# Half 1's attention and router sooner, GpSimd's root first, 60 unread products ahead of half 0's rows, in a four-layer Flamingo block

## The edit

Line numbers of the changed kernel are a few higher. Its parts:

- TensorE: 60 unread products instead of 36 ahead of half 0's pieces, and two ahead of each of four groups within them; `router_x((2, 3))` goes from behind the third piece's transposes to ahead of the first piece's products, `router(1)` from behind the fourth to ahead of the second. The fourth group of router transposes has a bank of its own, which the similarity of half 0's later rows used before, so it waits for that to be read. `symmetric(0, 0)` goes ahead of half 1's first piece; 6 and 24 unread products instead of 10 and 14 follow the pieces.
- VectorE: `similarity_rows(1)` ahead of the masks, `attend(1)` directly behind them, other counts of `find`; moments of a tile beside the mix of the next (`rows_mixed`); half 1's `lows`, `top_find` and `top_weigh` one step earlier in the loop; `final(1)` in two steps.
- ScalarE: `softmax_rows(1)` ahead of `load_rows(0)`, `router_rows(1)`, `norm_rows` and `router_exp(1)` earlier; `load_rows(1)` ahead of `high_half(4)`; `weigh_rows` behind half 1's first transposed pieces; `high_half(6)` behind `mix_rows(0)`; the first silu ahead of `prep_weights(0)`.
- GpSimd: `rsqrt(4)` directly behind `add_rows`, `rsqrt(5)` ahead of `low_half(6)`, `gather(1)` ahead of `low_half(7)`.
- SP: in `load_spares` all 15 register loads ahead of the wait for the masks and of the copies.

```diff
-        ps_xr = [bank[1], bank[3], bank[1], bank[1]]
+        ps_xr = [bank[1], bank[3], bank[1], bank[7]]
...
                 sp.wait_ge(owner_set, h + 1)
+                owner = [sp.value_load(spare_e[0:1, h, j:j + 1], min_val=0, max_val=E0 - 1) for j in range(SPARE)]
                 sp.wait_ge(mask_ready, MB)
-                for j in range(SPARE):
-                    e = sp.value_load(spare_e[0:1, h, j:j + 1], min_val=0, max_val=E0 - 1)
+                for j, e in enumerate(owner):
...
-            for q in range(4, 7):
-                low_half(q)
             rsqrt(4, HT)
+            low_half(4)
+            low_half(5)
+            rsqrt(5, HT)
+            low_half(6)
+            gather(1)
             low_half(7)
-            rsqrt(5, HT)
-            gather(1)
...
+            softmax_rows(1)
             load_rows(0)
-            softmax_rows(1)
             routed_rows(0, 0)
             routed_rows(0, 1)
+            router_rows(1)
             expert_rows(0, 0)
...
+            load_rows(1)
             high_half(4)
             high_half(5)
-            load_rows(1)
-            weigh_rows(0, 1, 2, 3)
             routed_rows(1, 0)
             routed_rows(1, 1)
+            weigh_rows(0, 1)
             expert_rows(1, 0)
+            weigh_rows(2, 3)
...
+            silu_step(0, 1, I1)
             prep_weights(0)
-            silu_step(0, 1, I1)
...
-                if n == 27:
+                if n == 26:
                     prep_rows(1)
-                if n == 30:
+                if n == 29:
                     top_rows(1)
...
-                        pe.wait_ge(xnt_copied, 3)
+                        pe.wait_ge(sim_used, HT)
...
+                    if isinstance(n, int) and n == 2 * NS - 1 and k == HT // 2 - 1:
+                        last.then_inc(bank_done, 1)
...
-            keep_busy(36, bank[0][:, :])
+            keep_busy(60, bank[0][:, :])
             routed_x(0, 0)
             routed_x(0, 1)
+            keep_busy(2, bank[0][:, :])
+            router_x((2, 3))
             experts(0, 0)
             routed_x(0, 2)
+            keep_busy(2, bank[0][:, :])
+            router(1)
             experts(0, 1)
...
+            symmetric(0, 0)
             experts(1, 0)
...
-            keep_busy(10, bank[0][:, :])
-            symmetric(0, 0)
+            keep_busy(6, bank[0][:, :])
             symmetric(0, 1)
-            keep_busy(14, bank[0][:, :])
+            keep_busy(24, bank[0][:, :])
...
+                for t in tiles:
+                    rows_mix(h, t)
+                    done[t] = rows_mark[0]
+                    if t > tiles[0]:
+                        steps.need(done[t - 1])
+                        done[t - 1] = steps(moments(X[:, t - 1, :], t - 1))
...
-            find(2)
+            find(5)
             assign_spares(0)
...
+            similarity_rows(1)
             for m in range(2, MB):
                 mask_weights(m)
-            similarity_rows(1)
+            attend(1)
             weights_of_rows(0)
-            find(4)
-            attend(1)
-            find(3)
+            find(2)
             attended(1)
-            find(6)
+            find(7)
             choose(1)
...
+            find(2)
             rows_affine(0)
-            rows_mix(0)
-            rows_moments(0)
+            rows_mixed(0)
...
-                dve.wait_ge(down_ready, (h + 1) * NS)
+                dve.wait_ge(bank_done, 1) if h else dve.wait_ge(down_ready, NS)
                 for k in range(HT):
                     t = HT * h + k
+                    if h and k == HT // 2:
+                        dve.wait_ge(down_ready, 2 * NS)
...
-                if n == 27:
+                if n == 26:
                     lows(1)
+                if n == 29:
+                    top_find(1)
                 if n == 30:
-                    top_find(1)
-                if n == 31:
                     top_weigh(1)
```

30 lines of the change are left out of this document (22 added, 8 removed).

## The computation

```python
# 1: normalised rows against the context, softmax over 256
kv  = ctx @ W_k.T + b_k
sim = (einsum(layernorm(x), kv) @ kv.T) * 256**-0.5
x  += tanh(g0) * softmax(layernorm(sim) * gamma + beta)
# 2: top-1 of 32 experts, weights = ternary(weight) * mask[e]
logits = layernorm(x) @ router_w.T ; e = argmax(logits)
x  += tanh(g1) * (layernorm(x) @ (ternary * scale * mask[e]).T) * max(softmax(logits))
# 3: context similarity, its 76 largest of 256 per row kept
sim = (ctx @ Wq.T) (ctx @ Wk.T).T / 16
A   = sigmoid(sim) * (sim >= 76th largest of the row)
x  += tanh(g2) * ((1 - s) * layernorm(x) + s * (A + A.T) / 2)
# 4: top-8 of 64 experts and a shared expert, silu-gated
x  += tanh(g3) * (sum_e W[n, e] * down_e(silu(gate_e(y)) * up_e(y)) + shared(y)),  y = layernorm(x)
```

## Baseline

| | |
|---|---|
| device time, median of 3 runs | 409.98 us (407.95 to 410.47) |
| the profiled execution's own time | 406.02 us |
| its span, first to last instruction | 404.3 us |
| mean granted TensorE clock | 0.947 |
| busy: TensorE | 358.7 us (89%) |
| busy: VectorE | 272.6 us (67%) |
| busy: ScalarE | 181.1 us (45%) |
| busy: GpSimd | 163.0 us (40%) |

### Profiler output for the unedited kernel

One profiled execution on the slowest core, in us unless ns is written; L12 is line 12 of the kernel. 1 busy time (PEld: TensorE's weight loads), 2 busy tenths in 40 slices (PEclk: granted clock), 3 DMA queues, 4 the chain that ended last, 5 costly groups with the idle time before them and its releaser, 6 DMA issues. The chain is left out here.

```text
span 404.3 us, 7694 instructions
## 1 busy us (share of the span) xinstructions
PE 358.7 (89%) x2419; PEld 217.4 (54%) x2419; DVE 272.6 (67%) x711; ACT 181.1 (45%) x354; POOL 163.0 (40%) x180
## 2 busy tenths in 40 slices
PE   8987928643977899999899999969999999999995
PEld 2755426312644365546466666645665656656563
DVE  3999896999376585999784484557555555555454
ACT  3477736624744446544645446533323233332331
POOL 6937542437551349978699677220000000000000
PEclk9996967785999899999999999999999999999999
DMA  7899964686701444445355442004121221212211
GB/s 186 139 258 218 197 208 149 221 263 217 233 17 51 128 137 131 130 131 195 132 190 174 159 153 73 25 29 146 61 78 58 72 71 58 78 56 74 77 53 52
DMA packets 50346, 51.31 MB, mean 127 GB/s; under 512 B 6732, under 2 KB 41484, under 8 KB 50318
## 3 DMA queue, kind: packets, MB, share of 16 engines
q1 hardware_dynamic: 34430, 38.08, 30.0%
q0 software_dynamic: 9216, 6.29, 9.1%
q10 hardware_dynamic: 6672, 6.59, 5.1%
HBM read 44.13 MB, written 7.08 MB: 127 GB/s over the span
## 5 line engine op out<-in xcount | busy, mean ns | idle before, releaser
L1047 PE MATMUL bank<-early,gu 128*128 128x512 f16 x768 | 177.7, 381 | 3.0 <-DVE arena L1608 3.0
L1047 PEld LDWEIGHTS bank<-early,gu 128*128 128x128 f16 (+1 forms) x768 | 75.0, 98 | 83.0 <-issue 4.4
L499 ACT ACTIVATE arena<-arena 128x512 f16<-128x512 f32 (+1 forms) x66 | 41.6, 631 | 134.6 <-DVE arena L1624 133.8
L1074 PE MATMUL bank<-dp,arena 128*128 128x256 f16 (+1 forms) x768 | 94.2, 273 | 1.1 <-POOL arena L457 0.7
L1074 PEld LDWEIGHTS bank<-dp,arena 128*128 128x128 f16 x768 | 74.7, 98 | 23.5 <-POOL arena L457 2.7
L1608 DVE TENSOR_TENSOR arena<-arena,bank 128x512 f32<-128x512 f32 x64 | 43.9, 686 | 56.7 <-PE bank L1047 40.2
L457 POOL TENSOR_TENSOR arena<-arena 128x512 f16<-128x512 f32 (+1 forms) x33 | 38.3, 1161 | 51.1 <-ACT arena L499 51.1
L1624 DVE TENSOR_TENSOR arena<-arena,early 128x512 f32<-128x512 f32 x64 | 48.4, 756 | 7.5 <-DVE arena L1608 2.7
L740 ACT ACTIVATE arena<-bank 128x512 f32<-128x512 f32 (+1 forms) x66 | 38.7, 588 | 17.5 <-PE bank L1047 17.4
L406 POOL TENSOR_TENSOR gu<-stage,gu 128x512 f16<-128x512 f32 x32 | 39.0, 1219 | 7.4 <-ACT dp L499 7.4
L1634 DVE TENSOR_TENSOR arena<-arena 128x512 f16<-128x512 f32 (+1 forms) x33 | 22.8, 691 | 24.5 <-ACT arena L499 24.5
(11 more groups left out here) (184 smaller groups left out, 368.6 us busy)
## 6 DMA issues: line engine op xcount, KB each, us to landing
early<-token_weights SPq DMA_DIRECT2D x126, 128.0 KB, 2.9
stage<-in_gu_t SPq DMA_DIRECT2D x32, 256.0 KB
gu<-in_masks_t POOLq DMA_DIRECT2D x16, 256.0 KB, 22.5
stage<-in_dp_t SPq DMA_DIRECT2D x32, 128.0 KB
expert_rows<-arena ACTq DMA_DIRECT2D x12, 256.0 KB
dp<-gu SPq DMA_DIRECT2D x22, 128.0 KB, 2.3
routed_rows<-arena SPq DMA_DIRECT2D x1, 1536.0 KB, 17.5
arena<-routed_rows ACTq DMA_DIRECT2D x3, 512.0 KB, 5.1
```

Of the source, the lines that this page charges most:

```text
L499: return nc.scalar.activation(dst, src, ACT.Copy, scale=scale)
L1047: last = mm(dst[:, :], w, x16[:, h, b, c, :], start=(k == 0), stop=(k == 3 * C - 1))
L1074: last = mm(dst, inter16[0:m, s, a, k * P:(k + 1) * P], w, start=(q is None and j == 0 and k % 2 == 0), stop=True, skip_group_check=True)
```

## A guess before measuring

Time taken as the pair loop's start (133.40), the TensorE-bound loop and single waits, with VectorE's chain deciding the start. Gains 11.2 + 0.8 + 3.2 + 0.75 = 15.95 us, median 409.98 to 394.0; range 390.5 to 401.0.

## Measured

Run time went down by 3.9%.

| | before | after | ratio, 95% interval |
|---|---|---|---|
| median, first comparison | 410.23 us | 394.55 us (392.77 to 398.76) | 0.961 [0.954, 0.968] |
| median, second comparison | 411.15 us | 396.32 us (393.86 to 398.21) | 0.968 [0.962, 0.974] |
| profiled execution | 406.02 us | 392.77 us (clock 0.974) | |

The forecast was 394.0 us, between 390.5 and 401.0. The medians fell by 15.7 and 14.8 us, the profiled execution by 13.25 (forecast 15.95).

The account below looks back on a forecast made before the run.

Parts of the forecast that it names:

- Half 1's choice, 65.3: VectorE, half 1's router: the 3.68 us wait for logits goes and the choice comes at 65.3, 5.6 us earlier.
- The root first, mix factors at 101.4: GpSimd takes the root when asked for; VectorE's mix factors come at 101.4 instead of 111.4, 10.0 us earlier.
- Normalised rows at 107.1, transposes at 107.9: Half 0: mix factors to normalised rows 5.7 us instead of 6.9; TensorE's transposes 11.2 us earlier than 119.08.
- The experts' chain stays below: Scatter, load, pieces, gather, add: last added rows at 94, hidden behind VectorE's chain with some 2.5 us left.
- rival B: The experts' chain decides and the mix waits for ScalarE: gain 11 to 14 us, 396 to 399; chance 0.14.
- SP's copies: SP's spare-expert copies at 0.55 us each after hoisted loads, half 0's from 56.8 to 65.1; no term, thinnest cover.
- rival A: SP's copies, not its loads, take 1.24 us; TensorE and VectorE wait: gain 4.5, 405.5, mild 398 to 402; chance 0.12.
- The unread products: TensorE ahead of half 0's rows: 60 take 13.2 us; without their cover, low clock costs some 4 us, 1.8 beside VectorE.
- C: Rival: unread products run at the low clock, slower by 4.3 us, 414.3; chance 0.03.
- Silu sooner, 0.8: ScalarE's table load moves into its wait, third pair starts sooner: 0.8 us, with 0 to 1.4 possibly lost to clock.
- Preparation one pair earlier, 3.2 at a price of 0 to 0.7: Pair loop: TensorE's 3.20 us wait for half 1's token weights at 267.35 goes; price 0 to 0.7, taken as 0.
- The last update in two steps, 0.75: Kernel end: two of VectorE's four updates start at half the last products; last update and store 0.75 us earlier.

Follow-up runs that it names:

- the memsets: Kernel after plus eight unread VectorE memsets (3.02 us) behind half 1's choice: 397.75 us, 0.977; choice to half 0's normalised-row transposes grew by 2.90 us.
- the loads-between run: Kernel after with SP's register load again right ahead of each of the fifteen spare-expert copies: 401.59 us, 0.978.
- the last pair: The run of four edits (60 unread products), 392.09 us, and the same with 36 and no groups of 2, 392.62 us; both 0.958.
- the preparation-late run: Kernel after with half 1's preparation one pair later in the loop, where it stood before: 397.82 us, 0.969.
- The run of four edits: Kernel after with GpSimd low halves reordered, two threshold steps moved into the loop, final(0) sooner, four unread products in each of two TensorE idle times: 392.09 us, 0.958.
- the GpSimd memsets: Kernel after plus eight unread GpSimd memsets (2.92 us) between half 0's gathered rows and their addition: 394.96 us, 0.970.
- the root-alone run: Kernel before with only GpSimd's root ahead of low halves 4 to 6 and ScalarE's high halves 6 behind half 0's mixing: 408.97 us, 1.004.
- the gather-first run: Kernel after with GpSimd's gather of half 1 ahead of low halves 6 instead of behind them: 396.54 us, 0.963.
- the fewer-unread: Kernel after with 36 instead of 60 unread products ahead of half 0's rows and no groups of 2: 392.90 us, 0.959.
- root-late run: Kernel after with low halves 4 to 6 ahead of GpSimd's root and ScalarE's high halves 6 ahead of the last spare rows: 395.38 us, 0.972.

## Looking back

### Why the prediction was right, point by point

- **Half 1's choice, 65.3.** Measured 65.02, logits at 63.0 (63.5). VectorE's work from there is on the path one to one, as the memsets show, so these 5.9 us carry over. That the figure fits to 0.3 us is luck: the runs with the same lists up to there give 65.00 to 68.26.
- **The root first, mix factors at 101.4.** They were complete at 101.40. That this counted was the context: alone it is worth nothing, and without it the kernel after loses 3.06.
- **Normalised rows at 107.1, transposes at 107.9.** The first normalisation started at 106.85, but the transposes came at 108.71. The step that failed is the use of 1.46 us for the four normalisations: before they lay beside indirect transfers, now beside two subtractions on GpSimd, and they take 1.01 more. The trace of before held the sign, in half 1's four normalisations, which take 3.06 us beside GpSimd's subtractions:

```profile
236.99 3.06 DVE L1283 TENSOR_SCALAR XN<-X,mv,rstd 128x256 f32<-128x256 f32 x4 [0.31 <-POOL rstd L399]
```

- **The experts' chain stays below.** Last added rows at 93.24 (94), with 4.2 us to spare (2.5); rival B is out by the GpSimd memsets.
- **SP's copies.** The fifteen took 11.12, 0.74 each, not the 0.55 taken: most stand 0.65 apart, and one issue, at 64.48, took 1.81. The last one's issue ends at 68.23, not 65.1. TensorE waited 0.41 and 1.45 us for half 0's and half 1's copies (at 69.99 and 95.93), and VectorE not at all. The cover was thin, and the loads-between run shows its price, 6.8 us, in the way of rival A. "No term" was right only because this part of the change is in it.
- **The unread products.** 60 took 13.12 (13.2), so C is out; its own sum has a slip, since 60 products at twice 0.22 end at 69.3, not 68.5. The worth was overrated: without them I expected some 4 us less 1.8 beside VectorE. Measured are 0.25 and 1.1 in (b), since VectorE takes the logits late enough at either clock, and the medians show no gain (392.90 without them, 394.55 and 396.32 with them; 392.62 and 392.09 in the last pair).
- **Silu sooner, 0.8.** From the transposes to the first down product it is 0.77 less (17.71 against 18.48), but that is no proof: the same program needs 19.39 us in the other profile, 0.91 more than before, by the clock of the third pair (3.67 and 5.27 us, granted 0.74 and 0.51). The bound of 1.4 for the clock was too small. The spread from run to run, which the prediction took from the Trainium skill, "TensorE: Matmul & The Clock Gate", Part 1, and which no row then showed, is in these runs.
- **Preparation one pair earlier, 3.2 at a price of 0 to 0.7.** The 3.2 went, as the preparation-late run confirms. The price was 1.06: `final(0)` stands on VectorE behind the weighting of half 1's first step, which waits for token weights, and the down product waits for it. Before, the wait of 3.20 hid that. The run of four edits, where `final(0)` stands one step sooner, has no such wait.
- **The last update in two steps, 0.75.** From the last down product's end to VectorE's end it was 1.70 and is 1.05; from that product's start (398.64 and 386.03) to the span's end it was 5.66 and is 4.97: 0.69.

So the profiled execution's shortfall against 15.95, 2.7 us, is in the main the normalisations (0.8), the new loop wait (0.69) and `final(0)` (1.06). The first median came within 0.6 us of the forecast all the same (the second is 2.3 above). That is luck: both medians fell by more than the profiled execution did, where the forecast carries its gain over as it is.

The wait of 0.69 at 180.87 ends with VectorE's product that starts at 180.05. Ahead of this stands a threshold step of the search,

```profile
179.23 0.90 DVE L1238 SCALAR_TENSOR_TENSOR SIM<-SIM,t,XN 128x256 f32<-128x256 f32 x1
```

while before the same product follows the mix factors at once, and the threshold step comes 3.3 us behind it (190.36 and 193.65). The search is two steps further there than before, by the other counts of `find`. That this makes the wait is read from the trace; no run tested it. What makes a pause of 5.37 us on ScalarE before its copy of half 0's last piece (77.79) stayed open. It lies in the experts' chain, which had time to spare.

One reading of the prediction is loose: of the seven slices that it gives as 5, 6 and 7 in the earlier trace rows, one is a 9 and one an 8.

### What to carry to other kernels

A wait in a profile names what came last, not what it is worth: the wait of 5.91 us for the root was worth 0 alone and 3 us beside the other edits, and a copy loop that VectorE never waited for before costs 6.8 us once the work behind it comes sooner. Follow a late transfer through the queue of every engine that waits for it, down to the small instruction at its end that another engine needs. When work is moved, look at what runs on the neighbouring engine at the new place: here a short VectorE instruction ends only with the GpSimd subtraction that it meets.

### What the runs showed of the hardware that was not expected

VectorE's tensor-with-scalar instructions (TENSOR_SCALAR in the rows) that start while GpSimd makes a low half (a subtraction of 128 x 256 or 128 x 512 numbers) last until that subtraction ends. In the root-alone run the mix factor's first instruction ran from 104.89 to 106.02, and GpSimd's subtraction ended at 105.99; in the run of four edits 103.93 and 103.91; in the gather-first run 118.89 and 118.86. These are 128 x 4 numbers. In the kernel after, the first two of the four normalisations, 128 x 256 each, met a subtraction each:

```profile
106.85 1.13 DVE L1292 TENSOR_SCALAR XN<-X,mv,rstd 128x256 f32<-128x256 f32 x1
107.91 0.75 DVE L1292 TENSOR_SCALAR XN<-X,mv,rstd 128x256 f32<-128x256 f32 x1
```

```profile
107.80 0.71 POOL L408 TENSOR_TENSOR dp<-stage,dp 128x256 f16<-128x256 f32 x1
```

They ended 0.15 us behind the subtractions of 106.69 (1.15 long) and 107.80; the other two took 0.42 and 0.40. In the trace of before, half 1's first normalisation started 0.17 us ahead of a subtraction (237.32 and 237.49) and kept its 0.41 us, the next two, which started under one, took 1.25 and 1.24. The threshold search's MAX8 and MATCH_REPLACE8 beside the same subtractions kept their 0.40 to 0.43 us. Beside GpSimd's root, of 128 x 4 numbers, a short TENSOR_SCALAR was not held up: in the kernel after one ran from 60.54 to 60.77, the root from 60.50 to 61.54. The Trainium skill, "SBUF — State Buffer", section "Who interferes with whom", says that the two engines share a pair of ports, that `tensor_scalar` on VectorE can take it, and that whoever comes second is blocked for the other's whole instruction; the numbers beside the subtractions agree with that, the one beside the root does not. The gather-first instruction outlasted two subtractions, the second of which began after it had; no run shows why.

TensorE's clock falls at different places in executions of one kernel: the third pair's twelve products took 3.67 and 5.27 us in the two profiles of after. In the three runs with four unread products in each of the two idle times ahead of them, they took 2.75 or 2.76. So they did in the fewer-unread and the root-late run, which have no such products there (2.76 and 2.75); in the nine other profiles they took 3.67 to 5.27.
